# Routed experts: two chunks at a time from eight streams, with weights reloaded where the expert changes

## The diff under test

The chunks become 160 and are dealt out to eight streams of 20: the loop's step n takes chunk n % 8 * 20 + n // 8. Each stream has a weight buffer of its own, with `w1` and `w2` of one expert in one block, which is loaded only where the expert differs from that of the chunk before in the stream; else the table holds E_N and the transfer is skipped (`cond`). The loop works on duos, two neighbouring steps, with four duos in the ring. The inner width of 176 is split 128 + 48 in place of 88 + 88. The 48-wide rests (padded to 64 columns) of the two chunks of a duo go to the lower and the upper half of the array's columns, and in the outer product to the lower and the upper half of its rows. SP issues all transfers into SBUF; ACT no longer loads. PE works in the order turn (c), inner (c - 1), outer (c - 2). DVE and ACT take out two chunks with one instruction each, and GpSimd issues two scatters for a duo.

```diff
-CHUNKS = E_N + (PAIRS - E_N) // P
+CHUNKS = E_N + (PAIRS - E_N) // P + 1
+STREAMS = 8
+STREAM = CHUNKS // STREAMS
+DUOS = CHUNKS // 2
+IA, IB = 128, I_N - 128
+WW = KT * (IA + 64) + 2 * D
...
-RING = 6
+RING = STREAMS // 2
...
+    for k in range(2):
+        at = 2 * p + k
+        chunk = np.where(at < CHUNKS, at % STREAMS * STREAM + at // STREAMS, CHUNKS)
+        begins = (at < STREAMS) | (at >= CHUNKS)
+        c[:, 259 + k] = chunk
+        c[:, CST["former"] + k] = chunk - 1
+        c[:, CST["former"] + 2 + k] = np.where(begins, 0, E_N)
...
             def load(c):
                 s = c.slot(RING)
-                e, row = chunk_values(sp, c)
+                chosen = duo_values(sp, c)
                 if first(c.no):
                     sp.wait_ge(S["d_scat"], 16 * TT * TOPK * NB)
                 need(sp, "m_xT", c.no - (RING - 1))
                 need(sp, "m_ids", c.no - (RING - 1))
-                sp.dma_start(xc_row[s], x_rows[bass.ds(row, P), :]).then_inc(S[f"m_x{s}"], 16)
-                need(sp, "m_h", c.no - (RING - 1))
-                sp.dma_start(w1[s], d["e_w1"][bass.ds(e, 1)].rearrange("o p k i -> p (o k) i")).then_inc(S[f"m_w{s}"], 16)
+                for h, (_, row) in enumerate(chosen):
+                    sp.dma_start(xc_row[2 * s + h], x_rows[bass.ds(row, P), :]).then_inc(S[f"m_x{s}"], 16)
+                need(sp, "m_y", c.no - (RING - 1))
+                for h, (e, _) in enumerate(chosen):
+                    sp.dma_start(w_all[2 * s + h], d["e_w"][bass.ds(e, 1)].rearrange("o p c -> p (o c)"), cond=e < E_N
+                                 ).then_inc(S[f"m_w{s}"], 16)
...
             def turn_rows(c):
-                s, out = c.slot(RING), psum(c.slot(3))
-                pe.wait_ge(S[f"m_x{s}"], c.before(RING) * 16 + 16)
-                need(pe, "m_xT_out", c.no - 2)
-                for kt in range(KT):
-                    t = turn(out[:, kt * P:(kt + 1) * P], xc_row[s][:, kt * P:(kt + 1) * P])
+                s, out = c.slot(RING), psum(c.slot(2))
+                pe.wait_ge(S[f"m_x{s}"], c.before(RING) * 32 + 32)
+                need(pe, "m_xT_out", c.no - 1)
+                for h in range(2):
+                    for kt in range(KT):
+                        at = (h * KT + kt) * P
+                        t = turn(out[:, at:at + P], xc_row[2 * s + h][:, kt * P:(kt + 1) * P])
                 t.then_inc(S["m_xT"], 1)
 
             def inner(c):
-                s, n = c.slot(RING), c.slot(3)
+                s, n, to = c.slot(RING), c.slot(2), 2 + c.slot(2)
                 pe.wait_ge(S[f"m_w{s}"], c.before(RING) * 32 + 32)
                 pe.wait_ge(S["m_xT_out"], c.no + 1)
-                need(pe, "m_hs", c.no - 2)
-                for m in range(2):
+                need(pe, "m_hs", c.no - 1)
+                for h in range(2):
                     for kt in range(KT):
-                        mm = pe.matmul(bank[0:IH, 3 + n, m * P:(m + 1) * P], w1[s][:, kt, m * IH:(m + 1) * IH], xcT[n][:, kt, :],
+                        pe.matmul(psum(to, h * P, (h + 1) * P), w1[2 * s + h][:, kt, 0:IA], xcT[n][:, h * KT + kt, :],
+                                  start=(kt == 0), stop=(kt == KT - 1))
+                for kt in range(KT):
+                    for h in range(2):
+                        mm = pe.matmul(bank[h * 64:(h + 1) * 64, to, 2 * P:3 * P], w1[2 * s + h][:, kt, IA:IA + 64], xcT[n][:, h * KT + kt, :],
                                        start=(kt == 0), stop=(kt == KT - 1))
                 mm.then_inc(S["m_h"], 1)
 
             def outer(c):
-                s, n = c.slot(RING), c.slot(3)
+                s, n, to = c.slot(RING), c.slot(2), 4 + 2 * c.slot(2)
                 pe.wait_ge(S["m_hs"], c.no + 1)
                 need(pe, "m_y_out", c.no - 1)
-                for m in range(2):
-                    mm = pe.matmul(psum(6 + c.slot(2), 0, D), hs[n][:, m, :], w2[s][:, m, :], start=(m == 0), stop=(m == 1))
+                for h in range(2):
+                    rows = slice(h * 64, h * 64 + IB)
+                    pe.matmul(psum(to + h, 0, D), hs[n][rows, 2, :], w2b[2 * s + h][rows, :], start=True, stop=False)
+                for h in range(2):
+                    mm = pe.matmul(psum(to + h, 0, D), hs[n][:, h, :], w2a[2 * s + h], start=False, stop=True)
                 mm.then_inc(S["m_y"], 1)
 
-            chunk_loop(pe, [turn_rows, inner, None, outer])
+            duo_loop(pe, [turn_rows, inner, outer])
...
-            act.wait_ge(S["r_table"], 1)
-            chunk_loop(act, [load, None, None, silu])
+            duo_loop(act, [None, silu])
...
-                dve.tensor_scalar(ctab[:, 1::2], crow[:], float(P), None, ALU.add)
-                dve.tensor_scalar(ctab[:, 0::2], ce[:], float(E_N - 1), None, ALU.min).then_inc(S["r_tab"], 1)
-                dve.wait_ge(S["r_tab"], 1)
+                cr.step(dve.tensor_scalar(ctab[:, 1:4:2], crow[:], float(P), None, ALU.add))
+                cr.step(dve.tensor_scalar(ef[:], ef[:], float(E_N - 1), None, ALU.min))
+                cr.link(dve.tensor_scalar(ctab[:, 4:6], ce[:], float(E_N - 1), None, ALU.min))
+
+                cr.link(dve.tensor_tensor(ef[:], ef[:], ctab[:, 4:6], ALU.is_equal))
+                cr.link(dve.tensor_tensor(ef[:], ef[:], kept, ALU.mult))
+                dve.tensor_tensor(ctab[:, 0:4:2], ef[:], ctab[:, 4:6], ALU.max).then_inc(S["r_tab"], 1)
```

More of the change, by code:

```diff
@@ L53 @@
 FREQ_TILES = L // P
-RING = 6
+RING = STREAMS // 2
 YG = 4
-HEAD = 9
+HEAD = RING
 LN_EPS, RMS_EPS = 1e-5, 1e-6
@@ L69 @@
 VEC_N = 28
-CST = {"ident": 0, "iota": 128, "region": 192, "parts": 256, "chunk": 259, "token": 261, "heads": 261 + TT, "gather": 261 + TT + P}
-CST_N = 261 + TT + 2 * P
+CST = {"ident": 0, "iota": 128, "region": 192, "parts": 256, "chunk": 259, "token": 261, "heads": 261 + TT, "gather": 261 + TT + P,
+       "former": 261 + TT + 2 * P}
+CST_N = CST["former"] + 4
 CSB = {"ident": 0, "ones": 128, "before": 256, "causal": 384}
@@ L86, in constants @@
         c[:, 256 + n] = np.isin(p // R_MOD, groups)
-    c[:, 259] = 2 * p
-    c[:, 260] = 2 * p + 1
+    for k in range(2):
[5 more added lines that the diff above has]
+        c[:, CST["former"] + 2 + k] = np.where(begins, 0, E_N)
     c[:, 261:261 + TT] = (np.arange(TT) * P + p[:, None]) * TOPK
     c[:, CST["heads"]:CST["heads"] + P] = p[:, None] // HD == p[None, :] // HD
-    c[:, CST["gather"]:] = (p[:, None] % PAIR < HD) & (p[:, None] % HD == p[None, :] % R_MOD)
+    c[:, CST["gather"]:CST["gather"] + P] = (p[:, None] % PAIR < HD) & (p[:, None] % HD == p[None, :] % R_MOD)
     blank = np.full((E_N + SPARE + 1, P, XW - D), -1, np.float32)
@@ L141, in build @@
         part_of, chunk_no, token_row = cst[:, 256:259], cst[:, 259:261], cst[:, 261:261 + TT]
-        same_head, gather = cst[:, CST["heads"]:CST["heads"] + P], cst[:, CST["gather"]:]
+        same_head, gather = cst[:, CST["heads"]:CST["heads"] + P], cst[:, CST["gather"]:CST["gather"] + P]
+        former_no, kept = cst[:, CST["former"]:CST["former"] + 2], cst[:, CST["former"] + 2:CST["former"] + 4]
         identb, onesb, beforeb = csb[:, 0:128], csb[:, 128:256], csb[:, 256:384]
@@ L230, in build @@
         ce, cb, co, crow = (sb(n, [P, 2]) for n in ("ce", "cb", "co", "crow"))
-        ctab, table = sb("ctab", [P, 4]), gs[0:1].rearrange("p a b -> p (a b)").bitcast(I32)
+        ef, ctab, table = sb("ef", [P, 2]), sb("ctab", [P, 6]), gs[0:1].rearrange("p a b -> p (a b)").bitcast(I32)
         scr = h1T[:].rearrange("p a b -> p (a b)")[:, 0:6 * E_N].rearrange("p (n e) -> p n e", n=6)
         cn, cum, pad_e = scr[:, 3], scr[:, 4], scr[:, 5]
-        dead = [[t[:].rearrange("p a b -> p (a b)"), 0] for t in (w_in, w_up, w_down, fwd, inv, sh_gu, ssm, a_w["q"], a_w["k"], a_w["v"])]
+        dead = [[t[:].rearrange("p a b -> p (a b)"), 0] for t in (w_in, w_up, w_down, fwd, inv, products.rearrange("p n f d -> p (n f) d"), ssm, a_w["q"], a_w["k"], a_w["v"],
+                                                                 b_w["q"], b_w["k"], b_w["v"], tabA, tabB, tabD, b_wo, b_a)]
         def again(rows, a, b):
@@ L244, in ring @@
             return [again(*shape) for _ in range(n)]
[L246 to L251, removed]
+        w_all = [t[:, 0, :] for t in ring(STREAMS, P, 1, WW)]
+        w1 = [t[:, 0:KT * (IA + 64)].rearrange("p (k i) -> p k i", k=KT) for t in w_all]
+        w2a, w2b = [t[:, WW - 2 * D:WW - D] for t in w_all], [t[:, WW - D:WW] for t in w_all]
+        xc_row = [t[:, 0, :] for t in ring(STREAMS, P, 1, XW)]
+        xcT, hs, yc = ring(2, P, 2 * KT, P), ring(2, P, 3, P), ring(RING, P, 2, D)
+        outb = [t[:, 0, :] for t in ring(YG, P, 1, D)]
         yg = [t[:].rearrange("p a b -> p (a b)")[:, 0:TOPK * D].rearrange("p (k d) -> p k d", k=TOPK) for t in (w_in, w_up, actT)]
@@ L257, in build @@
                 .rearrange("p (k c) -> p k c", k=ON_PE) for n in "qk" for t in range(2)]
-        ids = [sb(f"ids{n}", [P, 1], I32) for n in range(RING)]
```

(94 more changed lines are left out.)

2 lines of the change are left out of this document (1 added, 1 removed).

## What the kernel has to compute

```python
E, I, K = (64, 176, 6)                     # experts, inner width, experts per token
probs = softmax(x @ gate_w.T)              # x: 2048 x 256
topk_w, topk_idx = top_k(probs, K)
topk_w = topk_w / sum(topk_w)
h = silu(einsum('th,eih->tei', x, experts_w1))
y = einsum('tei,ehi->teh', h, experts_w2)
routed_out = einsum('teh,te->th', y, combine)   # combine: topk_w at topk_idx, else 0
return routed_out + shared_out
```

## The kernel as it stood

| | before |
|---|---|
| time, median of 3 | 1178.93 us |
| the profiled execution: time / span | 1176.42 us / 1174.4 us |
| mean granted clock of TensorE, share of full speed | 0.946 |
| PE busy | 1016.8 us (87%), 6301 instructions |
| DVE busy | 684.0 us (58%) |
| ACT busy | 365.5 us (31%) |
| POOL busy | 485.9 us (41%) |
| DMA | 184.76 MB, mean 157 GB/s |

### One profiled run, no edit

How to read it: one execution, slowest core, us unless ns; L and a number is a source line. 1 busy time by engine, 2 the same in 40 slices (tenths; PEclk the granted TensorE clock), 3 DMA queues, 4 the chain that set the end, 5 groups by cost and what they waited for, 6 DMA issues and landing times. The chain is left out here.

```text
span 1174.4 us, 23512 instructions
## 1 busy us (share of the span) xinstructions
PE 1016.8 (87%) x6301; PEld 845.5 (72%) x6301; DVE 684.0 (58%) x2250; ACT 365.5 (31%) x1114; POOL 485.9 (41%) x626
## 2 busy tenths in 40 slices
PE   5467899999999998989999887469999999999966
PEld 4345677777877877867777666358888888889855
DVE  1733447677666857766776546435555555555546
ACT  1023426335344344254353341011111111111333
POOL 0412214128046164172281451335555555555612
PEclk8777899999999999999999899679999999999989
DMA  9239980041321400410411310159999999999776
GB/s 359 79 85 312 282 145 2 23 105 43 81 57 40 116 28 28 116 37 18 107 48 57 79 38 6 51 157 305 309 305 303 308 301 295 302 299 318 239 277 233
DMA packets 129993, 184.76 MB, mean 157 GB/s; under 512 B 29749, under 2 KB 99989, under 8 KB 127517
## 3 DMA queue, kind: packets, MB, share of 16 engines
q1 hardware_dynamic: 94720, 104.41, 32.9%
q10 hardware_dynamic: 22989, 45.98, 11.3%
q0 software_dynamic: 12240, 33.83, 8.1%
HBM read 123.09 MB, written 61.60 MB: 157 GB/s over the span
## 5 line engine op out<-in xcount | busy, mean ns | idle before, releaser
L601 POOL DMA_INDIRECT y_rows<-sh_gu,ids x133 | 131.0, 985 | 60.0 <-POOL spare L290 56.8
L1094 ACT ACTIVATE inv<-bank 88x256 f32<-88x256 f32 x159 | 60.4, 380 | 270.8 <-PE bank L932 270.8
L539 POOL TENSOR_TENSOR prob<-prob,rec 128x512 f32<-128x512 f32 x96 | 101.1, 1054 | 87.3 <-DVE rec L1312 86.5
L1028 ACT ACTIVATE prob<-bank,nmx 128x128 f32<-128x128 f32 (+1 forms) x256 | 104.8, 428 | 64.0 <-DVE nmx L1306 63.1
L1528 DVE COPY sh_gu<-bank 128x256 f32<-128x256 f32 x133 | 56.5, 425 | 99.4 <-PE bank L941 99.1
L941 PE MATMUL bank<-w_in,inv 88*128 88x256 f32 x428 | 109.8, 379 | 0.0
L1306 DVE TENSOR_REDUCE nmx<-bank 128x2 f32<-128x512 f32 (+1 forms) x96 | 65.4, 687 | 72.6 <-PE bank L746 65.2
L564 POOL DMA_INDIRECT x_rows<-x_copy,desti x84 | 87.1, 1037 | 15.7 <-issue 15.7
L1021 ACT ACTIVATE probT<-bank 128x512 f32<-128x512 f32 x96 | 57.4, 597 | 74.5 <-PE bank L633 73.4
L941 PEld LDWEIGHTS bank<-w_in,inv 88*128 88x128 f32 x428 | 72.7, 190 | 6.0
L554 POOL TENSOR_TENSOR products<-z,products 128x512 bf16<-128x512 f32 x8 | 9.2, 1153 | 147.1 <-ACT products L1009 147.1
(11 more groups left out here) (264 smaller groups left out, 2257.4 us busy)
## 6 DMA issues: line engine op xcount, KB each, us to landing
w_in<-in_e_w ACTq DMA_DIRECT2D x107, 176.0 KB
w_down<-in_e_w SPq DMA_DIRECT2D x105, 176.0 KB
x_rows<-sgt SPq DMA_DIRECT2D x2, 8192.0 KB, 36.7
fwd<-x_rows SPq DMA_DIRECT2D x78, 132.0 KB
w_up<-in_e_w SPq DMA_DIRECT2D x54, 176.0 KB
w_up<-in_e_w ACTq DMA_DIRECT2D x52, 176.0 KB
w_down<-x_rows SPq DMA_DIRECT2D x54, 132.0 KB
stack_q<-q_parts SPq DMA_DIRECT2D x16, 384.0 KB, 5.6
```

The costliest lines, as they stand in the source:

```text
L539: pool.tensor_tensor(p, p, r, ALU.mult).then_inc(S["b_scaled"], 1)
L601: pool.indirect_dma_start(y_rows, bass.IndirectOffsetOnAxis(ap=ids[s][:].bitcast(U32), axis=0), yc[s], None).then_inc(S[f"m_st{s}"], 16)
L1028: i = act.activation(prob[:, u % PROBS, h * w:(h + 1) * w], psum(u % 2, h * w, (h + 1) * w), ACT.Exp, bias=nmx[:, u, h:h + 1], accum_out=s ...
L1094: act.activation(hs[n], bank[0:IH, 3 + n, 0:2 * P].rearrange("p (a b) -> p a b", a=2), ACT.Silu).then_inc(S["m_hs"], 1)
```

## Measured

New time over old: 0.9761, so faster.

The kernel after takes 1149.26 us (median of four runs, 1146.49 to 1154.83) against 1177.75 us before (1174.39 to 1183.09): a ratio of 0.9761, 95% interval 0.9725 to 0.9796, 28.5 us less. The profiled execution took 1150.18 us with a span of 1148.3 us.

A forecast was written before the change was run, and what follows sets the result against it. TensorE was taken to bound the expert loop, DMA close behind. The loop was to fall from 328 to 290 us, 38 us less, with about 5 us given back: net 33 us less, 1146 us, range 1120 to 1172.

The forecast's parts named there:

- the limit of the expert loop: Expert loop: TensorE bounds it at PE busy 97%, with DMA busy 95 to 96% at about 300 GB/s.
- The 2.06 us for a chunk of 128 rows: Expert loop before: 678 matmuls in 100 us, fourteen a chunk, read as one chunk every 2.06 us.
- The first step that failed: Expert loop weights: 72 loads of 448 KB replacing 318 of 176 KB pay little alone, as PE hardly waits for transfers.
- partly overlapping tails: Narrow instructions of a chunk pair: partial overlap gives 3.70 us a pair, 1.85 a chunk; full overlap 1.68; 1.81 taken.
- the 0.33 us read for two turns: Timeline before: two turns of a chunk take 0.33 us; the pair's turns were put at 0.66 us.
- the second step that failed: Tails of a pair: each f32 product is two instructions of one tile in a row, so they overlap only partly.
- the forecast's three slots of 0.215 us: Outer tails of a pair: 3 slots of 0.215 us in place of 4, 0.65 us in all.
- 38 us: Expert loop: 160 x 1.81 = 290 us against 159 x 2.06 = 328 us, 38 us less.
- The mis-sized term: Expert loop after: a chunk takes 1.81 us, so 160 chunks take 290 us.
- The 5 us given back: First pair waiting for 1.2 MB, six more small DVE steps and a coarser drain cost about 5 us.
- The rival: Expert loop: no overlap, 448 KB bursts stall pairs; 12 us more, 1191 us; slower by over 1% given 0.08.

## Afterwards

### Why the prediction came out as it did

The forecast was 1146 us with a range of 1120 to 1172, and 1149.3 us were measured: 28.5 us less than before, where 33 were forecast. The main cause of the gain is work on TensorE that runs side by side: with the same loop and the same transfers, but both products split 88 + 88 without any sharing of the array, the kernel took 1167.2 us, so sharing is worth 18 us. The other 10.5 us (7 to 13 by the interval) are mostly time in which the loop before stood behind its transfers: without sharing, TensorE's own time in the loop was as before (309 and 310 us), but the drawn-out time fell from 15.5 to 3.6 us. How much of that is due to the skipped loads, to the work on two chunks at a time or to the deeper ring was not measured.

- TensorE was said to be the limit of the expert loop, with the DMA engines close behind it. Right, and what it rests on was misread in one point. The 2.06 us for a chunk of 128 rows were an average; the undisturbed step was 1.96 us, and 15.5 us of the loop were drawn out by waits. The first step that failed is the reason given why less weight traffic pays little, "since PE hardly waits for transfers now": everything apart from sharing the array gave 10.5 us. The waits that the profile charges to TensorE, 3.5 us for weights in 200 us, are a third of the 12 us that the distances from one step to the next show there. One step of 3.58 us among them waited for VectorE, and that for a scatter to land.
- The number of bytes doesn't explain those 10.5 us. With every chunk loading the old 352 KB of weights again the new kernel took 1148.8 us, no more than with skips, at a DMA share of 0.99 to 1.00 and 340 GB/s. And the kernel before with its two weight transfers merged into one, issued by SyncE alone and with longer pieces, took 1169.9 us against 1176.9. Whether the length of the pieces, the one queue, or ScalarE freed of issuing paid there stays open. Skipping reloads does matter for the block as it is built: 448 KB for every chunk took 1171.8 us, 22.6 us more.
- A duo (two chunks) was to take 3.70 us with partly overlapping tails, the 48-wide rests of the inner width, and 3.62 us (1.81 a chunk) were then taken. The undisturbed duo in the trace takes 3.61 us, and that the forecast met it is luck. No reason was given for going from 3.70 to 3.62, and the parts were off both ways: the turns took 0.43 us and not 0.66 (the 0.33 us read for two turns held 0.1 us of waiting), the full inner instructions 0.99 and not 0.94, the full outer ones 0.97 and not 0.86. That the tails of a pair overlap only partly, since each float32 product is two instructions in a row, is the second step that failed: they start within 10 ns of each other, and with the four products of the column tails in another program order the time stayed (1150.2 us). What took the rest of the overlap back are the switches: undisturbed full instructions start every 0.11 us (128 columns) and 0.22 us (256), but the last full inner one is followed by 0.21 us, the last inner tail by 0.21 us, and the first full group behind the row halves takes 0.97 us in place of 0.87. That is 0.1 us three times a duo, and the first slot of the inner tails takes 0.05 us more. Besides, a pair of row-half instructions takes 0.315 us, not 0.215; as only two such slots follow each other, the runs don't tell how much of that is the switch. Four halves in two slots of 0.315 us are 0.63 us; the forecast's three slots of 0.215 us are 0.65. One error hid the other.
- The Trainium skill, TensorEngine Tiling (Array Packing), Key Properties, says that a change of the tiling mode drains the engine; the trace fits that, with 0.1 us at each of the three changes. The Trainium skill, TensorE: Matmul & The Clock Gate, Part 3, says that matmuls start in program order without exception; in the run with the changed order the first product of the upper half started at 906.44 us, ahead of the second of the lower half, whose instructions started at 906.70 and which stands before it in the kernel's source, so here the measurement decides.
- Where the gain of sharing sits was not asked: with the outer tails over all 128 rows one after the other, and the column halves kept, the kernel took 1166.2 us. By the medians the row halves are worth 17 us and the column halves 1 us, which is within the spread; by the loops of the profiled executions (297.9, 308.2 and 312.8 us) they are worth 10 and 5 us. The row halves give more by either.
- The loop was to give 38 us, of which 5 were given back. From first to last turn the loop got 27.3 us shorter in the profiled runs (325.2 to 297.9), and the drain behind it, up to the first gather of the closing loop, 4.5 us longer (10.5 to 15.0 us). The undisturbed steps gave 158 x 1.96 - 79 x 3.61 = 24.4 us and the waits only 3 us (15.5 before, 12.7 after). After, TensorE waits for rows that queue behind 448 KB blocks; for those of the second duo it waited 4.2 us. The mis-sized term is the new step: 1.81 us a chunk left no room for waits, the mean was 3.77 us a duo or 1.885 us a chunk, and 160 x 0.075 = 12 us were lost by it. The 5 us given back stood for fill and drain, and the drain alone took nearly all of them. The first turn came 3.9 us earlier in the profiled execution, which hid some of this; the work ahead of it is the same.
- The rival, no overlap of the halves and bursts of loads that stall duos, 1191 us, did not come: even with every 448 KB block loaded the time was 1171.8 us. Stalls did come, 12.7 us of them, but the halves overlapped.

### What to carry to other kernels

Where an engine seems to be the limit at 97% busy, look at the distance from one step to the next: its commonest value is the engine's own time, and what the mean has above it is waiting that the sums of idle time show only in part. Before cutting bytes from transfers that seem to run close to the limit, try the same bytes in one transfer with long pieces on one queue: here that gave 7 us. Halves of the array do run side by side in float32, but every change between full and part costs about 0.1 us here, so it pays where the shared instructions are long (256 columns, 10 to 17 us) and little where they are short and few (128 columns, 1 to 5 us).

### What the runs showed of the hardware that was not expected

- The loop before moved 301 GB/s at a DMA share of 0.95 to 0.96, with weights in pieces of 1408 and 2048 bytes, and 311 GB/s at 0.96 with pieces of 2816 bytes. The faster loop moved 340 GB/s at 0.99 to 1.00 with pieces of 2816 bytes and 359 to 365 GB/s at 1.00 to 1.01 with 3584. A DMA share of 0.95 did not tell how many bytes would still fit.
- At a DMA share of 0.99 to 1.00 the loop ran as fast as at 0.72 to 0.77 (1148.8 and 1149.3 us).
- Products on two halves of the columns started in pairs, whatever their order in the program.
- Two full-length instructions on 48 rows each, side by side, took a slot of 0.315 us next to a switch, where a single one over all rows takes 0.215 us among its like.
- A change between full instructions and halves of the columns or rows added about 0.1 us, at each of three changes a duo.
